# Causal cross attention with a feed-forward block: the next batch's first stack issued ahead of the input loads and the stores

## The edit

In round 1, the block that issues the stack moves from behind the stores to directly behind the shift rows (and the load of `y`, which is in round 0 only). The loads of the inputs two batches ahead and the stores of the batch two behind come after it. Their waits are unchanged.

```diff
                         sp.dma_start(y_of(rep, -1)[:], x_rows[it - 1]).then_inc(res_loaded, 16)
+                    if live(rep, off) and r == 1:
+                        after(sp, st_full, SLOTS * n)
+                        sp.sem_inc(sp_passed)
+                        load_stack(it + off, g)
                     if r == 1 and live(rep, 2):
                         if live(rep, 1):
                             sp.wait_ge(x_lo, LO_PIECES * (it + 2))
@@
                             sp.wait_ge(z_ready, QT * (it - 2) + 2 * u + 2)
                             sp.dma_start(out_rows[it - 2][:, 2 * u:2 * u + 2, :], z[:, 2 * u:2 * u + 2, :])\
                               .then_inc(stored, 16)
-                    if live(rep, off) and r == 1:
-                        after(sp, st_full, SLOTS * n)
-                        sp.sem_inc(sp_passed)
-                        load_stack(it + off, g)
```

## The program it belongs to

```python
q = (query @ Wq + bq).reshape(b, s, 16, 16).transpose(0, 2, 1, 3)      # k, v likewise, from ctx
scores = jnp.einsum('bhqd,bhkd->bhqk', q, k) / jnp.sqrt(16)
attn = jax.nn.softmax(jnp.where(j < i, scores, -1e30), axis=-1)
attn = attn.at[:, :, 0, :].set(0.0)
ctx = jnp.einsum('bhqk,bhkd->bhqd', attn, v).transpose(0, 2, 1, 3).reshape(b, s, d)
x = layer_norm(query + ctx @ Wo + bo, ln1_g, ln1_b)
out = layer_norm(x + jax.nn.relu(x @ W1 + b1) @ W2 + b2, ln2_g, ln2_b)
```

## The kernel as it stood

| what | value |
|---|---|
| median of 3 runs (lowest, highest) | 627.86 us (626.98, 628.28) |
| profiled execution: time, span | 627.98 us, 626.3 us |
| busy: TensorE, VectorE, ScalarE, GpSimd | 91%, 73%, 58%, 52% |
| shares of the chain that ended last: PE, DVE, SyncE's queue, DMA | 61%, 14%, 11%, 3% |
| of it SyncE's queue at L454 (stack) | 10% |
| start of the first group's stack, by repetition -1 to 6 | 21.23, 70.87, 123.10, 192.33, 262.30, 331.56, 401.17, 470.42 us |
| end of the last middle part ahead of it (L705) | 21.21, 70.84, 123.07, 192.30, 262.27, 331.53, 401.14, 470.39 us |
| a group's 12 stack issues, where none stalled | 7.67 us |
| TensorE's idle time on stack DMAs, 335 to 348 us | 2.6 us, 4 times |
| shift rows of group 4 (from 262 to 290 us): issued, first used | 278.81, 286.33 us |
| DMA from issue to landing, median: stack piece, shift, x_in, c_in, store | 2.4, 1.7, 4.0, 5.1, 3.7 us |

### Its profile

How to read it: one execution, slowest core, us unless ns; L and a number is a source line. 1 busy time by engine, 2 the same in 40 slices (tenths; PEclk the granted TensorE clock), 3 DMA queues, 4 the chain that set the end, 5 groups by cost and what they waited for, 6 DMA issues and landing times.

```text
span 626.3 us, 12291 instructions
## 1 busy us (share of the span) xinstructions
PE 568.8 (91%) x4076; PEld 384.1 (61%) x4076; DVE 457.5 (73%) x1607; ACT 363.2 (58%) x647; POOL 324.3 (52%) x441
## 2 busy tenths in 40 slices
PE   6178979999999999999998999999999999899795
PEld 3115435656875677747775677647765676566675
DVE  2286877887789777987789777986789758833845
ACT  4403756778366863778366753778366844684260
POOL 6642514744386634953485535851494525434753
PEclk8657989999999999999999999999999999989999
DMA  8764454353216323353216413443315312100001
GB/s 263 164 104 67 108 92 73 108 97 52 38 50 158 60 40 73 123 94 51 49 40 165 68 30 80 125 80 51 53 52 102 62 30 64 43 27 1 18 17 35
DMA packets 39007, 47.10 MB, mean 75 GB/s; under 512 B 11168, under 2 KB 22304, under 8 KB 38944
## 3 DMA queue, kind: packets, MB, share of 16 engines
q1 hardware_dynamic: 38944, 46.31, 35.1%
HBM read 16.65 MB, written 4.19 MB: 33 GB/s over the span
## 4 chain that ended last, share of the span: by engine, by line
PE 61%; DVE 14%; SPq 11%; issue 5%; DMA 3%; ACT 3%; POOL 1%; ACTq 0%; POOLq 0%; DVEq 0%
PE scratch L906 37%; SPq L454 10%; PE o_ps L964 8%; PE scores_T L947 7%; PE scores L928 7%; DVE scores L762 4%; PE scratch L971 2%; DVE stat L780 2%; ACT x_T_hi L699 1%; DVE maxima L762 1%; DMA qk_stack<-shift 1%; DMA probs<-in_L_xattn_Wq_dram 1%; DVE y L794 1%; DMA qk_stack<-qk_part 1%; DVE hid_lo L858 1%
## 5 line engine op out<-in xcount | busy, mean ns | idle before, releaser
L762 DVE CUSTOM_DVE_ANT_0 scores<-scores,mask 128x384 f32<-128x384 f32 (+3 forms) x512 | 239.5, 513 | 66.8 <-PE scores L928 65.4
L660 ACT ACTIVATE probs<-scores_T 128x512 f32<-128x512 f32 x320 | 181.1, 597 | 118.8 <-PE scores_T L947 115.0
L542 POOL TENSOR_SCALAR_AFFINE_SELECT probs<-probs 128x512 f32<-128x512 f32 x128 | 80.8, 643 | 188.0 <-ACT probs L660 188.0
L928 PE MATMUL scores<-qk_stack 96*128 96x384 bf16 (+3 forms) x512 | 124.2, 315 | 22.4 <-DMA qk_stack<-qk_part 16.7
L947 PE MATMUL scores_T<-qk_stack 98*128 98x384 bf16 (+3 forms) x512 | 119.2, 306 | 6.5 <-DMA qk_stack<-shift 5.0
L928 PEld LDWEIGHTS scores<-qk_stack 96*128 96x128 bf16 x512 | 39.9, 99 | 82.2 <-DVE maxima L762 32.0
L964 PE MATMUL o_ps<-probs,v_aug 128*32 128x512 f32 (+3 forms) x1024 | 85.7, 443 | 0.0
L906 PE MATMUL scratch<-w_hi,hid_hi 128*128 128x256 f32 x256 | 75.3, 294 | 1.4 <-ACT hid_hi L699 1.4
L947 PEld LDWEIGHTS scores_T<-qk_stack 98*128 98x128 bf16 x512 | 41.6, 99 | 52.7 <-issue 21.3
L906 PE MATMUL scratch<-w_lo,hid_hi 128*128 128x256 f32 x256 | 72.4, 283 | 0.0
L906 PE MATMUL scratch<-w_hi,hid_lo 128*128 128x256 f32 x256 | 72.2, 282 | 0.0
(11 more groups left out here) (120 smaller groups left out, 1054.6 us busy)
## 6 DMA issues: line engine op xcount, KB each, us to landing
qk_stack<-qk_part SPq DMA_DIRECT2D x384, 64.0 KB, 2.4
c_in<-in_ctx_T_dram SPq DMA_DIRECT2D x8, 512.0 KB, 5.1
x_in<-in_x_T_dram SPq DMA_DIRECT2D x8, 512.0 KB, 4.0
out_dram<-z SPq DMA_DIRECT2D x16, 256.0 KB, 3.7
y<-in_x_dram SPq DMA_DIRECT2D x7, 512.0 KB, 3.4
probs<-in_L_xattn_W_dram SPq DMA_DIRECT2D x1, 1024.0 KB, 9.9
v_aug<-in_L_xattn_W_dram SPq DMA_DIRECT2D x1, 1024.0 KB, 12.3
qk_stack<-shift SPq DMA_DIRECT2D x64, 4.0 KB, 1.7
```

The source lines that it names most:

```text
L542: nc.gpsimd.affine_select(out=part, in_=part, compare_op=ALU.is_gt, fill=0.0, base=0, pattern=[[0, GH], [1, P]], channel_multiplier=-1).th ...
L660: nc.scalar.activation(dst, bank, ACT.Exp, scale=SCALE).then_inc(exp_done, 1)
L762: last = nc.vector.tensor_tensor_reduce(bank[:, at:at + w], bank[:, at:at + w], earlier, 1.0, LOWEST, ALU.add, ALU.max, top[:, h, qt:qt + 1])
L928: last = nc.tensor.matmul(bank[:, at:at + w], q_stack[0:STACK, g, h, P * qt:P * qt + P], k_stack[0:STACK, g, h, 0:w], start=True, stop=True)
```

## Forecast, written ahead of the run

It took SyncE's queue to be the chain at the start and next batch, ScalarE's middle part to gate later stacks. +2.0 - 1.7 - 0.6 = -0.3 us gave 627.5 us, range 625.6 to 629.9.

## On the chip

About level: a run takes 0.45% less time than it did.

| what | before | changed |
|---|---|---|
| median (lowest, highest) of 22 runs each | 627.82 us (626.36, 630.52) | 625.25 us (623.42, 627.47) |
| ratio, 95% interval | | 0.9955 [0.9944, 0.9966] |
| profiled execution: time, span | 627.98 us, 626.3 us | 624.4 us, 622.7 us |

The change makes the kernel 0.45% faster, about 2.6 us.

A forecast was written before the change was run, and what follows sets the result against it.

The forecast's parts named there:

- the stall at the start: SyncE's first 36 stack issues: 3.7 us of stall, from loads and constants together; spreading them should save about 1.7 us.
- That the stack cannot start earlier: First group's stack, every batch: it waits for ScalarE's last middle part, 0.03 us ahead, so loads and stores before it cost nothing.
- The gain of the later batches: Later batches: first-group pieces no longer queue behind 1.5 MB; at most 1.1 us over the run, 0.6 taken.
- The cost of the loads between the stacks: Start and next batch, where SyncE's queue is the chain: the loads add 1.0 us to each, 2.0 in all.

## Looking back

### Why the prediction missed: the stall at the start was sized at half

The forecast was 627.5 us, no change, range 625.6 to 629.9. Measured were 625.25 us, faster by 0.45% and 0.35 us below the range. The prediction named the stages and the waits that moved, and one term of its sum was mis-sized.

**The main cause.** At the start, before the first batch's attention, SyncE issues 36 stack DMAs. The kernel is faster because the first 12 of them no longer share the DMA engines with 1 MB of input loads on top of the last constants. The 36 issues take 23.4 us instead of 26.7, the shift rows stand directly behind them in SyncE's queue, and TensorE waits for those rows. With the new order at the start alone the kernel took 624.04 us, ratio 0.9945 [0.9920, 0.9969]; with the new order everywhere but there, 629.12 us, 1.0027 [1.0006, 1.0048].

**That the stack cannot start earlier: right.** The prediction read the start of the stack 0.03 us behind ScalarE's last middle part and concluded that the work ahead of it was free. The changed kernel's timeline of the fifth batch shows the same; there the last middle part ended at 258.91 us:

```profile
258.93 8.31 SPq L454 DMA_DIRECT2D qk_stack<-qk_part  x12
267.35 0.52 SPq L441 DMA_DIRECT2D x_in<-in_x_T_dram  x1
267.92 0.47 SPq L442 DMA_DIRECT2D c_in<-in_ctx_T_dram  x1
268.43 0.98 SPq L513 DMA_DIRECT2D out_dram<-z  x2
269.53 8.46 SPq L454 DMA_DIRECT2D qk_stack<-qk_part  x12
278.04 1.22 SPq L461 DMA_DIRECT2D qk_stack<-shift  x2
281.64 7.69 SPq L454 DMA_DIRECT2D qk_stack<-qk_part  x12
```

The stack of the batch before starts 69.26 us ahead of this one and the next 69.27 behind: the shorter period of before. The shift rows end their issue at 279.26 us and the next round's stack, which waits for the round's end, starts at 281.64. Putting 2.3 us of issues ahead of them (269.53 - 267.24) cost nothing here. At the start the margin is thin: with the old order there and the new one everywhere else, ScalarE's middle part ended at 19.91 us, the second load's issue at 20.00, and the stack started at 20.12, so there the loads held it back, by about 0.2 us.

**The gain of the later batches: right.** Forecast 0.6 us, because two periods of before, from one batch's stack to the next, were longer than the others, 69.97 and 69.61 us against 69.23 to 69.26 (the prediction took 69.25 for the shortest). In the changed kernel both are 69.26 and 69.27. From repetition 1 to the last shift rows three traces with the old order in these batches took 421.80 to 421.88 us, three with the new one 420.86 to 421.13, about 0.8 us less. In the two long periods of before, TensorE stood idle for DMAs into the stack for 1.9 us (192 to 262 us) and 2.6 us (331 to 401 us); in the changed kernel for 0.4 us in all from 120 to 541 us.

**The cost of the loads between the stacks, 1.0 us at the start and 1.0 in the next batch: about right.** At the start the loads fill 1.28 us of the queue. In the next batch, the shift rows were issued 17.69 us after the stack began instead of 15.93, 1.8 us later, but at the next stack 0.8 of it was left. The traces with the old order took 52.23, 51.62 and 51.99 us from stack to stack, those with the new one 53.02 and 53.24. A sixth trace, with the old order there and the start's loads issued by ScalarE, took 52.98 and does not fit; its 24 issues there took 16.56 us, 0.7 more than before. So this term rests on single traces.

**The stall that is saved at the start: the step that failed.** The prediction found 3.7 us of stall (time over that of unhindered issues) in the 36 stack issues of the start, put it down to loads and constants together, and took off 1.7, as if the rest would follow the loads to their new place. Measured: 26.70 - 23.43 = 3.3 us saved, and in the two other kernels with the new order at the start 3.61 and 3.55. In the kernel before, nearly all of it lay in the first 9 issues, from 21.2 us until the second load had landed at 30.6 us; the 27 behind them took 0.59 us each at the median and 0.70 at most. The stall does not add up from two sources of a fixed size each. It needs both at once. In the changed kernel, with the constants alone in flight, the first 12 issues took 7.76 us, 0.1 over an unhindered group's 7.67. With the loads alone in flight the next 24 took 15.67, 0.3 over. The kernel before already showed the second number: behind the same 1 MB of loads, but long after the constants, 24 issues took 15.89 us. The prediction quoted it and did not follow it through. With 3.3 in place of 1.7, and 0.8 for 0.6, its sum would be 2.0 - 3.3 - 0.8 = -2.1 us, that is 625.8. Measured were -2.6 us, with an interval of the ratio that reaches from -3.5 to -2.1 us; the last half microsecond is no larger than that uncertainty.

**The range.** It ended at 625.6 us. All of the stall gone with 0.6 us from the later batches gives 2.0 - 3.7 - 0.6 = -2.3 us, about that end. With their whole 1.1 us it is -2.8 us or 625.1; that could be had from the same rows and was left outside.

**What is left open.** With the two loads of the start issued on ScalarE's queue, the run took 627.03 us, ratio 0.9991 [0.9968, 1.0014], and 36 issues still took 25.85 us, so most of the stall comes from traffic and not from the order in one queue. How the other 0.9 us divides was not tried; two traces with the same start differ by 1.3 us (26.70 and 27.99). Why the kernel with the new order everywhere but at the start came out slower than before, and not even with it, is open too: its start took 51.98 us in its trace against 49.64 in the kernel before, with the same order there. And why constants and loads together slow the issues, when neither does alone, no run shows. The medians do not resolve the microsecond of the next batch; it shows in single traces, one of which does not fit.

### What to carry to other kernels

Before costing a reorder in a DMA queue, find what its first wait is: work that stands inside a wait is free, and behind the wait it is paid, about 1 us here in the batch whose queue runs without a gap. Then look at what is in flight at each place where the moved transfer could stand, since a load that falls into a crowd slows the issues behind it, and the same load 8 us later slowed them by 0.3 us (3.3 us of 26.7 were saved here). Moving it to another engine's queue at the same moment helped little here (25.85 us for the 36 issues instead of 26.70), and when a stall has two suspects, compare stretches with one of them alone before giving each a share.

### What the runs showed of the hardware

Issue of a DMA is not a fixed cost. A 64 KB piece takes 0.59 us of SyncE's queue when it is free, and single ones up to 2.7 us with the loads on top of the constants. The row is of the stack issues from 20 to 28 us in the kernel with the new order everywhere but at the start.

```profile
L454 SPq DMA_DIRECT2D qk_stack<-qk_part x7: 592/1224/2712, 20.1 to 27.6; - x7
```

TensorE's clock falls in or behind such waits, and a longer wait does not mean more work at the low level. Stretches of the kernel before (us, busy time by engine, granted clock, DMA), the first of them the wait, then those of the changed kernel:

```profile
87.03:89.18 2.15, 0.00 (x0) 0.00 (x1) 1.08 (x6) 0.09 (x1) 0.70 (x2) 0.86 0.32 54
89.18:92.00 2.82, 2.82 (x8) 1.10 (x9) 1.52 (x4) 1.66 (x3) 0.00 (x0) 0.50 0.56 92
92.00:95.50 3.50, 3.50 (x23) 1.24 (x21) 2.48 (x9) 0.87 (x3) 0.63 (x1) 0.51 0.67 110
95.50:98.00 2.50, 2.46 (x26) 1.31 (x23) 1.75 (x9) 2.01 (x4) 0.00 (x0) 1.00 0.37 59
```

```profile
84.05:87.46 3.41, 0.00 (x1) 0.01 (x1) 1.07 (x6) 0.08 (x1) 0.69 (x2) 0.61 0.45 75
87.46:90.00 2.54, 2.54 (x7) 1.02 (x8) 1.38 (x4) 1.39 (x3) 0.00 (x0) 0.50 0.57 94
90.00:91.70 1.70, 1.70 (x6) 0.71 (x5) 1.39 (x6) 1.15 (x3) 0.07 (x1) 0.52 0.65 103
91.70:95.00 3.30, 3.26 (x37) 1.49 (x36) 2.61 (x13) 1.69 (x4) 0.57 (x1) 1.00 0.58 98
```

Before, TensorE worked from 89.18 to 95.50 us at 0.50 to 0.51 of full speed, the 1.2 GHz level, and then at 1.00, 2.4 GHz. In the changed kernel more of the slow time fell into the longer wait, granted 0.61 against 0.86, and the work ran at half speed for 4.2 us instead of 6.3. That fits what followed: the scores of that batch came 1.8 us later behind its stack (87.46 - 67.38 = 20.08 us, before 89.18 - 70.87 = 18.31), but the stack after it only 0.8 us later (53.02 against 52.23). The Trainium skill, "TensorE: Matmul & The Clock Gate", section "What's actually happening", names these two levels; the granted clocks of 0.50 and 1.00 agree.

The tail, which no kernel here changes, took between 79.5 and 83.9 us. Ahead of the first stack issue, where nothing was changed either, it was 19.75 to 21.23 us. A single execution of this kernel therefore says little about a change of 2 us; the stages of its trace say more.
